# A clear of 320 words by GpSimd between two row gathers of a graph layer

**Trace summary.** The page is one execution under the profiler, slowest core; times in us unless marked ns, Lnnn a source line. Parts: engine busy times, 40 slices in busy tenths (PEclk is TensorE's granted clock), DMA queues, the critical chain, the costliest instruction groups (busy, mean ns, idle before and its releaser), DMA issues.

```text
span 474.4 us, 6238 instructions
## 1 busy us (share of the span) xinstructions
PE 398.6 (84%) x2058; PEld 285.6 (60%) x2070; DVE 368.8 (78%) x731; ACT 244.9 (52%) x511; POOL 255.5 (54%) x268
## 2 busy tenths in 40 slices
PE   7999999997989998887599889789991999848940
PEld 4888888784878887763467655447581555424510
DVE  3999999987799999965999996899345899955300
ACT  4279777757799998914044333335422433322410
POOL 2344231333688568877456748834347788852330
PEclk9599999998799999999599999799996999986985
DMA  8989998410000133367224437632136678771550
GB/s 317 402 299 332 389 330 317 171 70 1 6 6 7 22 92 92 93 183 225 89 68 157 140 94 204 198 131 91 65 110 198 195 167 178 165 142 23 66 66 3
DMA packets 26998, 70.03 MB, mean 148 GB/s; under 512 B 7892, under 2 KB 8148, under 8 KB 24788
## 3 DMA queue, kind: packets, MB, share of 16 engines
q0 software_dynamic: 13056, 38.45, 31.0%
q1 hardware_dynamic: 13904, 31.16, 18.3%
q10 hardware_dynamic: 4, 0.00, 0.0%
HBM read 52.47 MB, written 17.13 MB: 147 GB/s over the span
## 4 chain that ended last, share of the span: by engine, by line
POOL 29%; issue 17%; PE 16%; DVE 8%; DMA 1%; ACT 1%; POOLq 0%
PE psum L1297 8%; POOL s_shared L1226 7%; PE psum L1392 5%; POOL s_shared L1248 4%; POOL out_dram L1238 4%; POOL s_x L1248 4%; POOL s_shared L1207 3%; POOL out_dram L1253 3%; POOL s_rs L1237 3%; DVE s_shared L795 2%; DVE s_shared L793 2%; POOL s_x L1243 2%; DVE s_x L809 1%; DMA w_out<-h_dram,s_near_rank 1%; POOL w_out L1248 1%
## 5 line engine op out<-in xcount | busy, mean ns | idle before, releaser
L1063 ACT ACTIVATE s_shared<-psum,seq_all 128x320 bf16<-128x320 f32 x192 | 81.7, 568 | 7.2 <-PE psum L1297 5.5
L1297 PE MATMUL psum<-s_shared 128*128 128x198 bf16 x768 | 76.3, 256 | 8.3 <-POOL s_shared L1207 6.6
L1297 PEld LDWEIGHTS psum<-s_shared 128*128 128x128 bf16 x768 | 68.7, 98 | 16.8 <-POOL s_shared L1207 9.9
L554 PE MATMUL psum<-w_seq,hT 128*128 128x272 f32 x256 | 64.2, 407 | 0.4 <-ACT w_seq L415 0.4
L1319 PE MATMUL psum<-w_out,hT 128*128 128x512 f32 x128 | 59.8, 612 | 2.5 <-ACT hT L1098 2.1
L1341 PE MATMUL psum<-w_qk,s_early 128*128 128x257 f32 x240 | 57.1, 392 | 0.0
L554 PEld LDWEIGHTS psum<-w_seq,hT 128*128 128x128 f32 x256 | 49.6, 198 | 10.5 <-ACT w_seq L415 0.5
L1341 PEld LDWEIGHTS psum<-w_qk,s_early 128*128 128x128 f32 x240 | 46.2, 198 | 6.9
L1226 POOL DMA_INDIRECT s_shared<-seq_dram,tab x30 | 38.1, 1269 | 9.2 <-issue 9.2
L1319 PEld LDWEIGHTS psum<-w_out,hT 128*128 128x128 f32 x128 | 25.4, 198 | 25.0 <-issue 24.3
L1207 POOL TENSOR_TENSOR s_shared<-s_shared 128x1056 f32<-128x1056 f32 x16 | 31.1, 1945 | 16.4 <-DVE s_shared L795 16.4
(11 more groups left out here) (264 smaller groups left out, 755.7 us busy)
## 6 DMA issues: line engine op xcount, KB each, us to landing
adj_ring<-in_adj_dram SPq DMA_DIRECT2D x16, 1024.0 KB, 8.1
seq_dram<-seq_all POOLq DMA_DIRECT2D x16, 264.0 KB, 3.6
x_ring<-in_x_dram SPq DMA_DIRECT2D x16, 256.0 KB, 8.3
h_dram<-h_t SPq DMA_DIRECT2D x16, 256.0 KB, 2.6
w_seq<-in_L_gnn_W_seq_dram SPq DMA_DIRECT2D x1, 1024.0 KB, 5.9
w_q<-in_L_gnn_W_q_dram SPq DMA_DIRECT2D x1, 1024.0 KB, 13.6
w_k<-in_L_gnn_W_k_dram SPq DMA_DIRECT2D x1, 1024.0 KB, 15.8
w_v<-in_L_gnn_W_v_dram SPq DMA_DIRECT2D x1, 1024.0 KB, 10.1
```

The source lines that it names most:

```text
L554: last = pe.matmul(bank[2 + 2 * (t % 2) + i][:, 0:SX // 2], hT[:, t % 2, c * P:(c + 1) * P], w_seq[:, c, i * (SX // 2):(i + 1) * (SX // 2) ...
L1063: last = act.activation(ind[i][:, j, PAD:], bank[4 + i][:, 0:LN], ACT.Sign, bias=seq_all[:, j, D + n:D + n + 1])
L1297: last = pe.matmul(acc(i)[:, k, 0:3 * W2], ind[i][:, j, k * P:(k + 1) * P], rhs.rearrange("p t w -> p (t w)"), start=(j == 0 and k != 1), ...
```

**Old kernel.**

| | before |
|---|---|
| median of 3 executions | 476.81 us (476.76 to 479.2) |
| profiled execution, its own time | 476.31 us |
| its span in the trace | 474.4 us |
| PE / DVE / ACT / POOL busy | 84% / 78% / 52% / 54% |
| mean granted TensorE clock | 0.919 of full speed |
| all gathers of `gather1` (L1248) | 40, 42.0 us busy |

**Computes.**

```python
h = jnp.maximum(_layernorm(x, axis=-1), 0.0)
x = x + _L0_gnn_ref(h, adj, ...)            # 16-head attention, ELU
h = jnp.maximum(_layernorm(x, axis=-1), 0.0)
x = x + _L1_gnn_ref(h, adj, ...)

def _L1_gnn_ref(sent_embed, adj_tensor, W_q, b_q, W_k, b_k, W_v, b_v):
    q = sent_embed @ W_q.T + b_q
    k = sent_embed @ W_k.T + b_k
    v = sent_embed @ W_v.T + b_v
    z = scale * (q @ k.T)
    spare_z = z * adj_tensor
    spare_z = jnp.where(spare_z == 0.0, -10000.0, spare_z)
    attn = jax.nn.softmax(spare_z, axis=1)
    return jax.nn.relu(attn @ v)
```

**Patch.** From the fifth gather of the second layer on (k >= 4 of 40), POOL writes zeros to 128 partitions x 320 float32 words of `sc`, a buffer of the first layer's attention scores that is no longer used. The clear stands ahead of the gather in POOL's program; from the sixth gather on POOL first waits until the clear before this one is done. The gather itself does not wait for the clear ahead of it. That makes 36 clears.

```diff
--- before.py
+++ after.py
@@ -758,6 +758,9 @@
         AHEAD_FROM = 9
         WARM_3 = 8
         NONE = -10000.0
+        BREAK_FROM = 4
+        paused = sem("paused")
+        idle = sc[:, 0:20, :]
         PARTS = [(0, 4), (5, 2), (7, 2), (9, 3), (12, 4)]
         first_of = {t0: g for g, (t0, n) in enumerate(PARTS)}
         with_slots = [sum(n > 0 for n in SLOTS[:k]) for k in range(T + 1)]
@@ -1245,7 +1248,12 @@
 
                 def gather1(t):
                     for s in range(SLOTS[t]):
-                        pool.indirect_dma_start(row(FIRST_SLOT[t] + s), None, h1_dram[:, :],
+                        k = FIRST_SLOT[t] + s
+                        if k > BREAK_FROM:
+                            pool.wait_ge(paused, k - BREAK_FROM)
+                        if k >= BREAK_FROM:
+                            pool.memset(idle, 0.0).then_inc(paused, 1)
+                        pool.indirect_dma_start(row(k), None, h1_dram[:, :],
                                                 bass.IndirectOffsetOnAxis(near_rank[:, FIRST_SLOT[t] + s:FIRST_SLOT[t] + s + 1], 0)).then_inc(got[t], 16)
 
                 def put(t):
```

**Outcome.** Change in run time: +2.2%.

With the clears the kernel takes 487.06 us, the median of ten runs (484.26 to 488.17), against 475.94 us for the kernel before (474.92 to 479.2). The medians are 11.1 us apart; the ratio estimated from all runs of both is 1.0217, with a 95% interval of 1.0189 to 1.0244, so about 10.3 us slower. The profiled execution took 483.76 us by its own time, 481.9 us by its span.

What follows compares the result with a forecast made beforehand. POOL's back-to-back stream of gathers was taken to set the end. 36 clears at 0.28 us add 10.1 us, plus 0.4 us for TensorE's clock: 476.8 + 10.5 = 487.3 us, range 484.0 to 490.5 us.

Steps and rivals of the forecast that it cites:

- What bounds the kernel there: POOL's back-to-back gathers from 351.75 to 418.76 us, then 4.32 us of landing, then VectorE, TensorE and the last stores.
- The price of a clear: Between POOL's gathers, each clear takes 0.37 us less about 0.09 us, adding 0.28 us; 36 add 10.1 us.
- The gathers' own time: In POOL's stream, the change removes nothing and only adds 36 clears; no term for longer gathers.
- The starting point: Time of the kernel before the change, taken as 476.8 us, to which 10.5 us were added.
- The clock: TensorE idles longer before the last part, so its clock may come back later; 0.4 us allowed.
- The rival that the prediction named: Clears hide in issue or descriptor writing: at most 0.07 us each, about 479 or 477 us; chance of within 0.5% 0.05.

**Why the prediction was right, and which of its terms were off.**

**The main cause.** The 36 clears lengthen GpSimd's own program ahead of the last gather, and that program sets the end. Between the first and the last gather start GpSimd has no idle time beyond 0.30 us of issue between two DMAs; the last gather must land before the last four tiles can get their weights. With a clear of 320 words the 0.30 us between two DMAs become 0.54 to 0.55 us, 8.6 us for all 36 (the gaps add up to 22.62 us in place of 14.04 us). That is the larger part of the 10.46 us by which the stretch grew in the traces, and the kernel became 10.3 us slower by the ratio estimated from the runs (1.0217, 1.0189 to 1.0244; the medians are 475.94 and 487.06 us). The other 1.9 us of the stretch are longer rows of the gathers and stores themselves, and why they are longer stays open.

**What bounds the kernel there** was read rightly. The prediction had back-to-back work of GpSimd up to the last gather, then its landing, then the tail. The landing was 4.32 us before and 4.25 us after, and VectorE, idle until it came, started 11.97 us later (435.07 against 423.10 us), as late as the last gather was (12.03 us). The Trainium skill, Perfetto Trace Analysis, section "DMA Instruction — SWDGE (GPSIMD)", says that the profiler's end of such an instruction is the end of descriptor generation and not of the data movement. The trace agrees: the last gather has a row of 0.95 us and its data let VectorE start 4.25 us after its start. Such rows add up to GpSimd's time, and only the last of them needs the landing on top.

**The price of a clear** was forecast as 0.28 us: its duration, estimated at 0.37 us, less 0.09 us, taken from a short operation between two DMAs. Measured were 0.38 us of clear and 0.17 us of issue in place of 0.30 us, a price of 0.24 us by the sum of the gaps. The duration was right. The net price was mis-sized by 0.04 us: the clear begins right at the end of the gather and not 0.03 us after, and the gap behind it is 0.16 to 0.17 us and not 0.18. So 10.1 us was forecast for 36 clears and 8.6 us measured.

**The gathers' own time** was taken as unchanged, which missed: 39 gathers took 42.54 us against 41.04 us, and seven stores 12.31 against 11.93 us, 1.9 us together. This made up for the term above. The starting point was off too: 476.8 us, a median of three runs, against 475.94 us of ten. So the forecast of 487.3 us came within 0.3 us of the measured 487.06 us partly by luck. These 1.9 us can't be put down to the words written: with 576 words the gathers took 39.94 us, less than the 41.04 to 41.51 us of the three traces without clears or with clears of one word or behind the gathers, and with the 320 words on one partition 43.70 us. That other moments of VectorE's and the DMA engines' work fall on them when the stream is shifted is a guess; no run isolates it.

**The clock.** The prediction allowed 0.4 us for a clock of TensorE that would come back later after a longer idle time. The trace shows the other sign. TensorE idled 10.38 us before the last part in place of 8.37 us, and the first eight matmuls after the first transposes of the tail took 4.49 us, against 5.60 us before and 3.43 us at full clock (chain of waits of the changed kernel):

```profile
442.46 4.49 PE psum L1400 x8
446.94 0.22 PE psum L1398
447.16 3.43 PE psum L1400 x8
```

In both traces the granted clock stands at its lower level, 0.50 (1.2 GHz), when these matmuls begin: at 430.49 us before, where it is 0.50 for all of 429 to 434 us, and at 442.46 us after. The 0.65 of the second row below is 3.5 us at 0.50 and 1.5 us at 1.00 if the clock rose once, so near 444.5 us, an estimate (stretches of the changed kernel: us, PE, PEld, DVE, ACT, POOL busy, PEclk, DMA share, GB/s):

```profile
436.00:441.00 5.00, 0.09 (x1) 0.09 (x2) 4.69 (x17) 0.42 (x2) 0.00 (x0) 0.50 0.47 62
441.00:446.00 5.00, 5.00 (x12) 2.76 (x13) 4.23 (x12) 2.30 (x4) 1.56 (x1) 0.65 0.18 11
446.00:452.00 6.00, 5.52 (x21) 2.93 (x21) 0.42 (x1) 1.53 (x3) 1.55 (x1) 1.00 0.55 73
```

In the traces of all six kernels these eight matmuls took 4.49 to 5.66 us: 4.50 us with clears of one word, where TensorE had idled only 6.35 us, and 4.99 us with clears of 576 words, after 12.56 us. In these six the time that the clock cost does not follow the length of the idle time.

**The rival that the prediction named**, the clears running in the shadow of the 0.30 us of issue or of the descriptor writing, with a time of about 477 to 479 us, was wrong for this size but right for another. With 320 words a part did overlap: of the 0.38 us of a clear 0.24 us was paid, but not the 0.07 us at most that the rival had. A clear of one word (0.11 us) disappeared wholly in the 0.30 us, and the kernel took 475.83 us, no different from before (1.001, 0.9974 to 1.0047). And a clear of 320 words on a single partition disappeared within the store ahead of it but for 0.04 us, which fitted into the 0.30 us, though not within a gather. A clear on all 128 partitions did not even there: its gap is 0.55 us after a store, too.

**That it is the place and the length, not the clears as such,** was shown by three variants. With the clears of 320 words written on one partition only, 1/128 of the data, the kernel still took 483.41 us (ratio 1.0201, 1.0123 to 1.0278), so it is not the amount written. With 576 words in a clear, the gap rose by 0.21 us for 256 words more, about 0.8 ns a word, near the 0.83 ns that two other clears in the trace before had given, and the kernel took 490.97 us. With the same 36 clears of 320 words behind the last gather, where GpSimd waits for ScalarE, the kernel took 477.76 us, 2.3 us above the kernel before (ratio 1.0049, 1.0016 to 1.0081) in place of 10.3 us.

**What to carry to other kernels.**

When an engine runs back to back on the chain that sets the end, price an inserted operation as what it makes of the gap: the time from the end of one instruction to the start of the next, with and without it, from a place in the trace where such a pair already stands. What fits into the gap is free (here a clear of 0.11 us, while one of 0.35 us behind a gather was not; nothing between was tried), the rest is paid every time. Work that must be done but isn't urgent goes where that engine waits for another one; with 36 clears ahead of the last gather the kernel was 10.3 us slower, with the same clears behind it 2.3 us.

**What the runs showed of the hardware.**

- Two indirect DMAs of GpSimd stood 0.30 us apart, and stayed there with a clear of 0.11 us between them; with longer clears the gap was the clear plus 0.16 to 0.17 us (0.51, 0.54 and 0.76 us for clears of 0.35, 0.38 and 0.59 us).
- A clear on one partition ran almost wholly inside the time of an output store ahead of it: its row begins at 387.52 us and is 0.62 us long, and the store runs from 386.16 to 388.10 us, so 0.04 us stands out. A clear on 128 partitions also has a row that begins inside the store, but it ended 0.38 us after the store did. Why was not tried.
- Three TENSOR_SCALAR operations of VectorE took 0.34 to 0.37 us instead of 0.17 to 0.18 us while GpSimd ran 14 clears in a row; TENSOR_TENSOR and TENSOR_REDUCE kept their 0.19 us. The Trainium skill, SBUF — State Buffer, section "Who interferes with whom", says that `tensor_scalar` can enter the two-port modes that contend with GpSimd for the shared port pair, and that `tensor_tensor` has no such mode. The rows agree; here it is a delay of about 0.18 us each. It also struck single TENSOR_SCALAR operations beside clears between the gathers, one of them up to 0.60 us (at 395.08 us in the kernel with 576 words, beside a clear from 395.05 to 395.64 us) and two of 0.28 and 0.34 us beside clears on one partition, while none between 340 and 440 us took over 0.20 us in the kernel before or with clears of one word. There it cost nothing that the chain shows, as GpSimd and not VectorE is the chain.
- The stretch from the last store's start to the end of the span has two lengths, 13.4 to 13.6 and 16.9 to 17.1 us. The longer one shows traffic 2 to 3 us before the end, when all data has moved, and between 470 us and the end the only packets are those of the instruction queues (kernel before, 457.5 to 474.4 us):

```profile
GB/s 131 24 0 0 48 58 78 170 208 53 5 0 0 0 0 0 0 0 0 0 0 0 0 0 0 0 0 0 0 0 0 0 0 39 39 0 0 0 0 0
...
q8 instruction: 1, 0.02, 0.4%
q14 instruction: 2, 0.02, 0.3%
```

and the shorter one has no such traffic there (changed kernel, 468.3 to 481.8 us):

```profile
GB/s 170 85 6 0 0 0 97 61 91 170 200 128 30 0 0 0 0 0 0 0 0 0 0 0 0 0 0 0 0 0 0 0 0 0 0 0 0 0 0 0
```

The shorter end is of the right size to explain why the profiled execution of the changed kernel, 483.76 us, lies 3.3 us under the median of its runs; of the ten runs two took 484.26 and 484.75 us and the other eight 486.13 us or more. That the late packets make the difference of 3.4 us is read from these traces and was not tested.
